# A transformer layer on one core: transposing the first LayerNorm's output by DMA, and another order at a block's end

## The diff under test

The high and low float16 parts of o1 are now made with the tokens on the partitions, from a LayerNorm that applies gamma and beta itself, and two DMA crossbar transposes (one for each part, 128 x 2,048 float16) bring them into the layout that `ffn1` reads. They are issued from SyncE's queue, and the parts lie in the space of the bfloat16 copies of x. `transpose_z` and `o1_chunk` are gone. In the last step `ffn2` of the last chunk comes first, then `ffn1` of the next block's first chunk, which waits for both transfers; `ffn1` of its second chunk follows. `add_ffn` now stands ahead of `hidden_low` of that step. In the first block the attention steps lie one step earlier, and some passes of the scores are moved.

```diff
@@ SyncE
+            def turn(n, slot):
+                if not isinstance(n, int) or n > 1:
+                    sp.wait_ge(ffn1_done, NJ * (n - 1))
...
+                for a, ready in ((0, gzhi_ready), (1, gzlo_ready)):
+                    sp.wait_ge(ready, n + 1)
+                    sp.dma_start_transpose(oT[:, slot, a].rearrange("p t c k -> p (t c) k"), gz[a]).then_inc(dma_oT, 16)
...
+            turn(1, 1)
+            for b in range(1, NB):
+                store(b - 1)
+                if b + 3 < NB:
+                    next_x(b + 3, (b + 3) % 2)
+                if b + 1 < NB:
+                    turn(b + 1, (b + 1) % 2)
@@ ScalarE
-            def o1_chunk(n, slot, c):
-                act.wait_ge(zT_done, NC * n + c + 1)
-                act.activation(o1hi[:, slot, c], aux[c % 2][:, :], ACT.Identity,
-                               bias=be1S[:, c:c + 1], scale=g1S[:, c:c + 1]).then_inc(o1hi_ready, 1)
...
-                act.activation(o1f[:, c % 2], aux[c % 2][:, :], ACT.Identity,
-                               bias=be1S[:, c:c + 1], scale=g1S[:, c:c + 1]).then_inc(o1f_ready, 1)
+            def o1_high(n):
+                act.wait_ge(z_ready, NT * (n + 1))
+                act.activation(gz[0], yz[:, :, :].rearrange("p t f -> p (t f)"), ACT.Copy,
+                               scale=sc[:, 1:2]).then_inc(gzhi_ready, 1)
@@ VectorE
-            def normalise(n):
+            def layer_norm1(n):
+                for t in range(NT):
+                    dve.wait_ge(mv_ready, NT * n + t + 1)
+                    dve.scalar_tensor_tensor(yz[:, t], yz[:, t], mv[:, 0, t, 0:1], g1B[:, :],
+                                             ALU.subtract, ALU.mult).then_inc(zg_ready, 1)
                 dve.wait_ge(rstd_ready[0], n + 1)
                 for t in range(NT):
-                    dve.tensor_scalar(yz[:, t], yz[:, t], mv[:, 0, t, 0:1], rstd[:, 0, t:t + 1],
-                                      ALU.subtract, ALU.mult).then_inc(z_ready, 1)
+                    dve.wait_ge(zg_ready, NT * n + t + 1)
+                    dve.scalar_tensor_tensor(yz[:, t], yz[:, t], rstd[:, 0, t:t + 1], be1B[:, :],
+                                             ALU.mult, ALU.add).then_inc(z_ready, 1)
...
+            def o1_low(n):
+                dve.wait_ge(gzhi_ready, n + 1)
+                dve.scalar_tensor_tensor(gz[1], yz[:, :, :].rearrange("p t f -> p (t f)"), sc[:, 1:2], gz[0],
+                                         ALU.mult, ALU.subtract).then_inc(gzlo_ready, 1)
@@ VectorE, start of the kernel
             low_w1(0)
-            normalise(0)
+            layer_norm1(0)
+            o1_low(0)
             dve.wait_ge(dma_w2[3], 16)
@@ VectorE, steps of a block
+                    if front and j == NJ - 1:
+                        add_ffn(b, slot)
                     if front or j < NJ - 1:
                         hidden_low(NJ * b + j + 1, (j + 1) % 2)
...
                     if j == 11:
-                        normalise(n)
-                    if j in Z_AT:
-                        for c in Z_AT[j]:
-                            o1_low(n, nslot, c)
-                    if j >= 12:
-                        residual(n, nslot, (j - 12,))
-                if front:
-                    add_ffn(b, slot)
+                        layer_norm1(n)
+                    if j == 12:
+                        o1_low(n)
+                    if j == 13:
+                        residual(n, nslot)
@@ TensorE
-            def transpose_z(n, c):
...
-                        mm = te.matmul(hps[s][:, :], w[:, c, cols_], o[:, slot, c],
-                                       start=(k == 0), stop=(k == 3 * NC - 1))
+                        mm = te.matmul(hps[s][:, :].rearrange("p (t k) -> p t k", t=NT), w[:, c, cols_],
+                                       oT[:, slot, o, :, c], start=(k == 0), stop=(k == 3 * NC - 1))
...
                 for j in range(NJ):
-                    if front and j == NJ - 1:
-                        te.wait_ge(o1hi_ready, NC * (n + 1))
-                        te.wait_ge(o1lo_ready, NC * (n + 1))
-                        ffn1(NJ * n, 0, nslot)
...
                     if not front and j == NJ - 1:
                         ffn2_last(NJ * b + j, j)
                     else:
                         ffn2(NJ * b + j, j, b)
+                    if front and j == NJ - 1:
+                        te.wait_ge(dma_oT, 32 * (n + 1))
+                        ffn1(NJ * n, 0, nslot)
```

More of the change, by code:

```diff
@@ L32 @@
 EPS = 1e-5
-Z_AT = {12: (0, 1), 13: (2, 3)}
-Z_AT_FIRST = {14: (0, 1, 2, 3)}
 def conv_seq_kernel(nc, x, wqT, wfc, w1T, w2T, b2, g1, be1, g2, be2, cols_in, pe_parts, pe_r, masks, out):
@@ L71, in conv_seq_kernel @@
         g1B = sb("g1B", [P, D])
-        addB = sb("addB", [P, D])
+        be1B = sb("be1B", [P, D])
+        b2B = sb("b2B", [P, D])
         g2B = sb("g2B", [P, D])
@@ L79, in conv_seq_kernel @@
         cols = sb("cols", [P, NJ + 2 * NC])
[L80 to L83, removed]
+        b1S = sb("b1S", [P, NJ])
         xb = sb("xb", [P, 2, NT, D])
@@ L91, in conv_seq_kernel @@
         y2 = sb("y2", [P, NT, D])
-        o1f = sb("o1f", [P, 2, TB])
-        o1 = sb("o1", [P, 2, 2, NC, TB], f16)
-        o1hi, o1lo = o1[:, :, 0], o1[:, :, 1]
+        oT = sb("oT", [P, 2, 2, NT, NC, P], f16)
         hf = sb("hf", [P, 2, TB])
@@ L140, in conv_seq_kernel @@
         wfcF = scr[:, 1].rearrange("p (c a k) -> p c a k", c=NC, a=2)
-        o1_slot1 = o1[:, 1].rearrange("p a c n -> p (a c n)").bitcast(f32).rearrange("p (j n) -> p j n", j=NC)
-        w2_st = [y2[:, :, :], o1_slot1, o1b[:, 1], o1b[:, 0]]
+        oT_slot1 = oT[:, 1].rearrange("p a t c k -> p (a t c k)").bitcast(f32).rearrange("p (j n) -> p j n", j=NC)
+        gz = [xp[:, a].rearrange("p t f -> p (t f)").bitcast(f16) for a in range(2)]
+        w2_st = [y2[:, :, :], oT_slot1, o1b[:, 1], o1b[:, 0]]
         w2_split_st = w2_st[0:3] + [y2[:, :, :]]
-        be1_st = o1f[:, 0, :]
-        b2_st = o1f[:, 1, :]
         acc = [pb(f"acc{t}") for t in range(NT)]
@@ L170, in conv_seq_kernel @@
         x1_ready, d1_ready, x2_ready, x3_ready = sem("x1_ready"), sem("d1_ready"), sem("x2_ready"), sem("x3_ready")
-        addB_ready = sem("addB_ready")
         ffn1_done, ffn2_done, last_acc_done = sem("ffn1_done"), sem("ffn2_done"), sem("last_acc_done")
@@ L178, in conv_seq_kernel @@
         o_done, ocx_ready, ao_done = sem("o_done"), sem("ocx_ready"), sem("ao_done")
-        y_ready, bn_ready, mv_ready, z_ready, zT_done = sem("y_ready"), sem("bn_ready"), sem("mv_ready"), sem("z_ready"), sem("zT_done")
+        y_ready, bn_ready, mv_ready, zg_ready, z_ready = sem("y_ready"), sem("bn_ready"), sem("mv_ready"), sem("zg_ready"), sem("z_ready")
         var_ready, rstd_ready = [sem("var1_ready"), sem("var2_ready")], [sem("rstd1_ready"), sem("rstd2_ready")]
-        o1hi_ready, o1f_ready, o1lo_ready = sem("o1hi_ready"), sem("o1f_ready"), sem("o1lo_ready")
-        o1g_ready, o1b_ready = sem("o1g_ready"), sem("o1b_ready")
+        gzhi_ready, gzlo_ready, dma_oT, o1b_ready = sem("gzhi_ready"), sem("gzlo_ready"), sem("dma_oT"), sem("o1b_ready")
         y2_ready, bn2_ready, mv2_ready = sem("y2_ready"), sem("bn2_ready"), sem("mv2_ready")
@@ L208, in _ @@
             load_x(1, 1)
-            sp.wait_ge(w2hi_ready, 1)
-            sp.wait_ge(w2lo_ready, 1)
-            sp.dma_start(w2_split_st[3], w2_v[3]).then_inc(dma_w2_again, 16)
+            def turn(n, slot):
+                if not isinstance(n, int) or n > 1:
+                    sp.wait_ge(ffn1_done, NJ * (n - 1))
+                if isinstance(n, int) and n == 1:
+                    sp.wait_ge(w2hi_ready, 2)
+                    sp.wait_ge(w2lo_ready, 2)
+                for a, ready in ((0, gzhi_ready), (1, gzlo_ready)):
+                    sp.wait_ge(ready, n + 1)
+                    sp.dma_start_transpose(oT[:, slot, a].rearrange("p t c k -> p (t c) k"), gz[a]).then_inc(dma_oT, 16)
             def next_x(n, slot):
@@ L219, in store @@
                 sp.dma_start(out_v[b], y2[:, :, :].rearrange("p t f -> p (t f)")).then_inc(dma_out, 16)
+            turn(0, 0)
+            sp.wait_ge(w2hi_ready, 1)
+            sp.wait_ge(w2lo_ready, 1)
+            sp.dma_start(w2_split_st[3], w2_v[3]).then_inc(dma_w2_again, 16)
             next_x(2, 0)
             next_x(3, 1)
[L223 to L228, removed]
+            turn(1, 1)
[5 more added lines that the diff above has]
+                    turn(b + 1, (b + 1) % 2)
             for t in range(NT):
@@ L273, in _ @@
             pool.tensor_tensor(norm[:, 3:4], norm2[:, 3:4], half[:, 1, 0:1], ALU.pow).then_inc(norm_w2, 1)
-            pool.wait_ge(dma_small, 16 * 3)
-            pool.wait_ge(addB_ready, 1)
+            pool.wait_ge(dma_rows, 16 * 3)
             pool.wait_ge(w2_last_squares, 1)
[L278 to L283, removed]
+            pool.wait_ge(z_ready, NT)
```

(111 more changed lines are left out.)

## What the kernel has to compute

```python
q = x @ Wq.T + _pe(S, D)[:, None, None, :]
...                                        # attention over S, 8 heads, gives out
attn_out = out.reshape(S, H, Wd, NH * depth) @ Wfc.T
o1 = _ln(x + attn_out, g1, be1)            # first LayerNorm
ffn = jax.nn.relu(o1 @ W1.T + b1) @ W2.T + b2     # W1: 2048 x 512, W2: 512 x 2048
return _ln(o1 + ffn, g2, be2)              # second LayerNorm
```

## Where the time went without the edit

| | |
|---|---|
| median of 3 runs (lowest to highest) | 1526.11 us (1525.83 to 1526.15) |
| the profiled execution: its time, its span | 1525.27 us, 1523.5 us |
| mean granted TensorE clock | 0.974 of full |
| TensorE busy | 1448.2 us, 95% |
| VectorE busy | 1038.5 us, 68% |
| ScalarE busy | 557.2 us, 37% |
| GpSimd busy | 86.9 us, 6% |
| chain that ended last | TensorE 88%, VectorE 7%, issue 3%, ScalarE 1% |

### Its profile

How to read it: one execution, slowest core, us unless ns; L and a number is a source line. 1 busy time by engine, 2 the same in 40 slices (tenths; PEclk the granted TensorE clock), 3 DMA queues, 4 the chain that set the end, 5 groups by cost and what they waited for, 6 DMA issues and landing times.

```text
span 1523.5 us, 22885 instructions
## 1 busy us (share of the span) xinstructions
PE 1448.2 (95%) x8372; PEld 699.6 (46%) x8372; DVE 1038.5 (68%) x2313; ACT 557.2 (37%) x742; POOL 86.9 (6%) x105
## 2 busy tenths in 40 slices
PE   4399799999999999999999999999999999999996
PEld 3144344444444444444444444444444444444442
DVE  6596866777767677776767777676777767654424
ACT  5453324324233432423343252334325243432421
POOL 0320000000000000000000000000000000000001
PEclk7599899999999999999999999999999999999998
DMA  9010000010000001000000100000010000000000
GB/s 351 27 59 1 31 29 31 1 59 2 29 31 29 31 2 59 1 29 32 29 31 0 59 2 29 31 29 31 2 59 1 29 32 28 1 0 29 1 28 28
DMA packets 12889, 49.87 MB, mean 33 GB/s; under 512 B 1248, under 2 KB 1504, under 8 KB 8800
## 3 DMA queue, kind: packets, MB, share of 16 engines
q1 hardware_dynamic: 11616, 46.67, 8.0%
q10 hardware_dynamic: 1152, 1.59, 0.4%
HBM read 31.47 MB, written 16.78 MB: 32 GB/s over the span
## 4 chain that ended last, share of the span: by engine, by line
PE 88%; DVE 7%; issue 3%; ACT 1%; POOL 0%; DMA 0%; DVEq 0%; POOLq 0%
PE hps L908 40%; PE acc L920 14%; PE acc L921 14%; PE acc L925 14%; PE aux L894 2%; DVE yz L561 2%; PE aux L875 1%; PE aux L855 1%; DVE scr L461 1%; PE aux L886 1%; DMA w1lo<-in_wqT 0%; DVE w L633 0%; DVE yz L547 0%; PE aux L878 0%; ACT w L378 0%
## 5 line engine op out<-in xcount | busy, mean ns | idle before, releaser
L908 PE MATMUL hps<-o,w1hi 128*128 128x512 f16 x2048 | 612.5, 381 | 8.6 <-DVE o L567 8.5
L345 ACT ACTIVATE hhi<-hps,colsS,cc 128x512 f16<-128x512 f32 x256 | 199.0, 777 | 894.5 <-PE hps L908 894.5
L575 DVE TENSOR_TENSOR hlo<-hf,hhi 128x512 f16<-128x512 f32 x256 | 179.2, 700 | 395.6 <-ACT hf L349 395.6
L920 PE MATMUL acc<-w,hhi 128*128 128x512 f16 x1020 | 388.1, 380 | 6.6 <-DVE y L602 5.1
L908 PE MATMUL hps<-o,w1lo 128*128 128x512 f16 x1024 | 389.6, 380 | 0.0
L921 PE MATMUL acc<-w,hhi 128*128 128x512 f16 x1020 | 388.0, 380 | 0.0
L908 PEld LDWEIGHTS hps<-o,w1hi 128*128 128x128 f16 x2048 | 200.6, 98 | 254.0 <-issue 15.4
L461 DVE SCALAR_TENSOR_TENSOR scr<-xb,wrB 128x512 f32<-128x512 f32 x480 | 307.1, 686 | 0.0
L925 PE MATMUL acc<-w,hlo 128*128 128x512 f16 x1020 | 262.6, 380 | 0.0
L349 ACT ACTIVATE hf<-hps,colsS,cc 128x512 f32<-128x512 f32 x256 | 197.0, 769 | 0.0
L920 PEld LDWEIGHTS acc<-w,hhi 128*128 128x128 f16 x1020 | 99.9, 98 | 125.4 <-DVE y L602 9.2
(11 more groups left out here) (136 smaller groups left out, 924.3 us busy)
## 6 DMA issues: line engine op xcount, KB each, us to landing
xb<-in_x SPq DMA_DIRECT2D x16, 1024.0 KB, 5.0
out_y<-y SPq DMA_DIRECT2D x15, 1024.0 KB, 4.3
w<-in_w1T SPq DMA_DIRECT2D x4, 1024.0 KB, 19.8
y<-in_w2T SPq DMA_DIRECT2D x2, 1024.0 KB, 9.7
o1b<-in_w2T SPq DMA_DIRECT2D x2, 1024.0 KB, 14.3
peb<-in_pe_parts SPq DMA_DIRECT2D x16, 96.0 KB, 4.8
w1lo<-in_wqT SPq DMA_DIRECT2D x1, 1024.0 KB, 6.5
w1lo<-in_wfc SPq DMA_DIRECT2D x1, 1024.0 KB, 13.5
```

Source lines behind the costliest of these rows:

```text
L345: act.activation(hhi[:, s], hps[s][:, :], ACT.Relu, bias=b1S[:, j:j + 1], scale=c1).then_inc(hhi_ready, 1)
L575: dve.tensor_tensor(hlo[:, s], hf[:, s], hhi[:, s], ALU.subtract).then_inc(hlo_ready, 1)
L908: mm = te.matmul(hps[s][:, :], w[:, c, cols_], o[:, slot, c], start=(k == 0), stop=(k == 3 * NC - 1))
L920: te.matmul(acc[t][:, :], hhi[:, s, tok], w2hi[:, j], start=(j == 0), stop=False)
```

## On the chip

The kernel now needs 1.2% less time.

The changed kernel takes 1507.86 us (median of 4 runs, 1505.79 to 1510.36) against 1525.97 us before; the ratio is 0.9882, with a 95% interval of 0.9863 to 0.9902. That is 18.1 us less, where 24 us less was forecast (1502 us, range 1492 to 1535). The profiled execution took 1505.79 us, with a span of 1504.0 us.

The account below looks back on a forecast made before the run. Away from the start TensorE was taken to bound the kernel, so what leaves its queue comes off the time: 1526 - 27 (transposes) + 3 (start) = 1502 us, with a range of 1492 to 1535 us.

Parts of the forecast that it names:

- The transposes leave TensorE's queue, 27 us for 14 blocks: TensorE, blocks after the first two: 16 transposes leaving its queue save 1.9 us a block as a mean, 27 us less.
- The two transfers fit into the 10 us between the low part and the next block's first chunk, due at 271.3: Block end: the pair, 0.5 MB each, has some 10 us before the next `ffn1`; fits even at half a plain load's rate.
- The start costs 3 us: Start: the pass leading to W2's scale stands behind about 6.7 us of new work; 3 us more, cold clock included.
- The end of the first block brings and costs nothing: End of the first block: VectorE is crowded before and after the change, so no change in time.
- The sum, 1526 - 27 + 3: Whole kernel: 1526 us, less 27 for the transposes, plus 3 at the start, gives 1502 us.
- The strongest way to the other side, slow transfers: Block ends: transfers take 8 us each, TensorE waits some 6 us at each of 15, 1592 us; slower overall 0.26.

## Looking back

### Why the prediction was nearly right, and what its sum lacked

The main cause of the outcome is that the transposes left TensorE's queue. TensorE was busy almost without a gap after the start (299.59 of 300 us), the 16 float32 transposes of a block stood in its queue, and a block now takes 86.65 us instead of 88.75 us. With sixteen transposes of a constant put back and all else of the change kept, the kernel took 1529.31 us, against 1507.86 us for the change and 1525.97 us for the kernel before. Point by point:

- **The transposes leave TensorE's queue, 27 us for 14 blocks.** Right, and a little low: 2.10 us for each block without a jump, where the forecast took 1.9 us; 29.4 us for 14. The idle transposes put back cost 1.75 us of that a block; the other 0.35 us was mostly the wait of the old ones for VectorE, whose LayerNorm ended at 255.96 with the first transpose at 256.02.
- **The two transfers fit into the 10 us between the low part and the next block's first chunk, due at 271.3.** Right. The high part was ready at 260.86 and the low part at 263.25, as forecast (261 and 263.5), and that chunk starts at 271.88. Each transposing transfer of 0.5 MB lands 4.5 us after its issue, where the forecast allowed 5 us each; no later block waits for one. The Trainium skill (Advanced Engine Details and Errata, X-Bar Transpose) says that transposing transfers are as fast as plain ones. Here 0.5 MB took 4.5 us, a plain 1 MB load 5.0 us and a plain 0.25 MB store 2.0 us, so by these landing times the transposing one was slower than a plain one of its size; it made no difference to the time.
- **The start costs 3 us.** Too low. The pass that leads to the scale of W2 starts at 63.83 instead of 57.75. TensorE then waits 7.98 us for W2's low part, the first `ffn2` starts at 83.90 instead of 82.06, and its matmuls stand 0.43 us apart, at the lower of the two clock levels (granted 0.51 from 80 to 90 us, against 0.99 before). The second chunk's `ffn2` starts 4.7 us later than before (91.99 against 87.25).
- **The end of the first block brings and costs nothing.** Wrong, and this offset the error at the start. Over the first block 2.9 us came back, where the kernel before had TensorE wait 5.13 us for the LayerNorm and then run the transposes: the second block's first `ffn2` starts at 188.67 instead of 186.90. Some 8 of its matmuls ran at the lower clock instead of some 14, which gave another 1.2 us. These causes are read from the timeline; no run took one of them away. From there on the changed kernel is only 0.6 us behind (`ffn2` of its second chunk at 195.59 against 194.97), not 3 us. That the two errors nearly cancel is luck.
- **The sum, 1526 - 27 + 3.** This step failed most, by a term that it lacked: what leaves TensorE's queue was taken to come off the time in full. It did so in the blocks without a jump of TensorE's loop. In the blocks after a jump the change took away as much, but 1.1 to 1.6 us of idle time appeared after each of six jumps. A block with a jump is on average 1.57 us longer than one without (88.22 against 86.65 us), 9.4 us over six; before, it was 0.07 us longer. With this term the sum for the two profiled executions closes: 29.4 us, less 9.0 us for the jumps, 0.4 us for the last of the 14 blocks, which gained less, and 0.6 us for start and first block, is 19.4 us, and they lie 19.5 us apart (1525.27 and 1505.79 us). The medians lie 18.1 us apart, as the profiled execution of the changed kernel is its fastest.
- **The strongest way to the other side, slow transfers.** It did not come about: 4.5 us each, not 8.

What makes the idle time is the place of the loop in TensorE's program, not what the change computes. TensorE's instructions reach it in packets of 16 KB, and after each of the six jumps it goes on 1.3 to 1.5 us after the second packet has ended. The change shortened the program ahead of the loop, by some 84 instructions as counted from the two sources, and so moved the loop's first instruction close to the end of one of these 16 KB units. With 84 empty instructions put ahead of the loop of the changed kernel the six idle times vanished and it took 1497.17 us, 10.7 to 11.3 us less than without them. With 184 ahead of the loop of the kernel before, six idle times of 0.9 to 1.8 us appeared at the same matmul as in the changed kernel, and it took 1533.99 us, 9.8 us more than the kernel before on that chip. With the old order at a block's end and the crossbar transposes kept, they stayed. In the trace ten packets come for each pair of blocks, in both kernels, so the loop is fetched anew each time round. The Trainium skill (Runtime: NRT & Kernel Launch, Instruction fetch mechanics) says that an engine fetches its instructions in order, in 16 KiB blocks, and that a taken branch out of the blocks at hand forces a fetch before execution goes on; the traces here agree, and show the stall for the block behind the target: the gap stands at the 8th matmul after the jump.

The other part of the change, the order at a block's end, brings nothing that can be seen: with the old one, and all else of the change kept, the kernel took 1502.94 us, against 1507.86 and 1508.48 us in the two measurements of the change. Whether the new order costs those 5 us is open. Some of the difference may be the varying price of a jump, since the second of these measurements had two kinds of idle time after its jumps; that is argued, not shown. The old order together with the 84 empty instructions was not run.

### What to carry to other kernels

Where one engine is busy without a gap, cost what leaves its queue by the distance between the starts of its neighbours, and then ask whether the way round, here two transfers of 0.5 MB in a window of some 10 us, is off its path. Where the trace shows that a loop's instructions are fetched anew each time round, look at the first matmuls after each jump back. Here a gap there came and went with the number of instructions ahead of the loop, and 84 empty ones in an idle stretch were worth 10.7 us, over half of what the real change brought. Until that is looked at, a difference of half a per cent between two versions of such a kernel says little about what they compute. The view of waits named no cause for most of these gaps and a wrong one for some; the end of the instruction packet named the right one.

### What the runs showed that was not expected

- Moving the loop's start, with nothing in the loop changed, changes the time of this kernel by up to 11 us, 0.7%: 84 empty instructions took the changed kernel from 1508 to 1497 us, and 184 took the kernel before from 1524 to 1534 us. In the kernel before, twelve instructions (184 in place of 172) moved the gap from the 13th matmul after the jump to the 8th, and made it longer by about as much as those matmuls last: 0.2 to 0.6 us became 0.9 to 1.8 us. So TensorE can use the next unit some 3 us after the jump's first matmul, and the matmuls that stand ahead of the unit's end hide a part of it.
- In this kernel a transposing transfer of 128 x 2,048 float16 between two places of the on-chip memory lands 4.4 to 5.1 us after its issue, in 32 cases. In the block whose rows are shown nothing else was under way: x had been issued at 242.73, with 5.0 us to its landing, and y at 222.76.
